# Fewer waits in ScalarE's queue, and epsilon added to the layer norms' variances by POOL instead of DVE

### What does this kernel compute?

```python
def _ln(x, w, b):
    mu = jnp.mean(x, axis=-1, keepdims=True)
    var = jnp.mean(jnp.square(x - mu), axis=-1, keepdims=True)
    return (x - mu) * jax.lax.rsqrt(var + EPS) * w + b
...
ln_out = _ln(hidden_states, ln_w, ln_b)
q = _fp8_linear_pertensor(ln_out, wq, wq_scale, q_in_scale).reshape(b, s, g, hpg, d)
q = _ln(q, qln_w, qln_b)
k = _fp8_linear_pertensor(ln_out, wk, wk_scale, k_in_scale).reshape(b, s, g, d)
k = _ln(k, kln_w, kln_b)
v = _fp8_linear_pertensor(ln_out, wv, wv_scale, v_in_scale).reshape(b, s, g, d)
core = _gqa(q, k, v).reshape(b, s, nh * d)
...
x = x + jnp.tanh(g_xattn[0]) * _L0_xattn_ref(_layernorm(x, axis=-1), ctx_2048, ...)
x = x + jnp.tanh(g_ffn[0]) * _L0_ffn_ref(_layernorm(x, axis=-1), ...)
```

### Which lines change?

On ScalarE, `copy_q` and `square_q` no longer wait twice for the same projection, `copy_q` no longer waits for the transposes of the cross-attention queries two steps back, and `exp_self` no longer waits for `d_rl` of two steps back; ScalarE's loop has 309 instructions instead of 318. On DVE, `statistics` ends with the aggregation, and the wait for it and the addition of epsilon are gone. On POOL, `root` adds epsilon, waits for its own result, and then takes the root.

```diff
--- before.py
+++ after.py
@@ -184,7 +184,7 @@
         fr_st, fr_var, fr_rs, fr_sub, fr_z1, fr_z2, fr_T, fr_ya, fr_yd, fr_q, fr_xq, fr_xk = (sem("fr_" + n) for n in (
             "st", "var", "rs", "sub", "z1", "z2", "T", "ya", "yd", "q", "xq", "xk"))
         ctx_lo_done = sem("ctx_lo_done")
-        fr_map = sem("fr_map")
+        fr_map, fr_ve, ta_ve = sem("fr_map"), sem("fr_ve"), sem("ta_ve")
 
         ta_st, ta_var, ta_rs, ta_sub, ta_z, ta_T, ta_hi, ta_lo = (sem("ta_" + n) for n in ("st", "var", "rs", "sub", "z", "T", "hi", "lo"))
 
@@ -683,16 +683,17 @@
                     return A0[:, :].rearrange("p (t k d) -> p t k d", k=2, d=D)
 
                 def square_q(n, p, t):
-                    done(act, (mm_q0, mm_q1)[t], n)
                     if t == 0:
                         done(act, d_ssq, n - 2)
+                    else:
+                        done(act, mm_q1, n)
                     o, u = q_tile(t)
                     nc.scalar.activation(sq[:, p, u, :], o, ACT.Square).then_inc((a_q0, a_sq1)[t], 1)
 
                 def copy_q(n, p, t):
-                    done(act, (mm_q0, mm_q1)[t], n)
                     if t == 0:
-                        done(act, mm_qT, n - 2); done(act, mm_qxT, n - 2)
+                        done(act, mm_q0, n)
+                        done(act, mm_qT, n - 2)
                     o, u = q_tile(t)
                     last = nc.scalar.activation(raw[:, p, u, :], o, ACT.Copy)
                     if t == 1:
@@ -736,7 +737,6 @@
                     o, s, r = (S1, d_m0, a_e0) if h == 0 else (S0, d_m1, a_e1)
                     done(act, s, n)
                     if h == 0:
-                        done(act, d_rl, n - 2)
                         done(act, d_pl, n - 2)
                     for t in range(ST):
                         j = h * ST + t
@@ -905,7 +905,7 @@
                 held[0] = (held[0] + 1) % HOLDS
                 nc.vector.memset(hold_cell[:, held[0]:held[0] + 1], 0.0)
 
-            def statistics(first, bst, mv, ve, seen, s, svar):
+            def statistics(first, bst, mv, seen, s, svar):
 
                 for t in range(ST):
                     last = nc.vector.bn_stats(bst[:, t, :], first(t))
@@ -914,17 +914,15 @@
                 hold()
                 for t in range(ST):
                     last = nc.vector.bn_aggr(mv[:, t, :], bst[:, t, :])
-                last.then_inc(s, 1)
-                dve.wait_ge(s, seen + 2)
-                nc.vector.scalar_tensor_tensor(ve[:, :], mv[:, :, 1], 1.0, epst[:, :], ALU.mult, ALU.add).then_inc(svar, 1)
+                last.then_inc(svar, 1)
 
             def front1(fb):
-                statistics(lambda t: tile(xs, fb * ST + t), bst, mv, ve, fb * 4, fr_st, fr_var)
+                statistics(lambda t: tile(xs, fb * ST + t), bst, mv, fb * 2, fr_st, fr_var)
 
             def front2_stats(fb):
                 done(dve, fr_z1, fb)
                 hold()
-                statistics(lambda t: z[:, t, :], bst, mv, ve, fb * 4 + 2, fr_st, fr_var)
+                statistics(lambda t: z[:, t, :], bst, mv, fb * 2 + 1, fr_st, fr_var)
 
             def front_scale(fb):
 
@@ -949,7 +947,7 @@
             def tail1(tb):
                 done(dve, d_x1, tb)
                 hold()
-                statistics(lambda t: tile(xs, tb * ST + t), bst2, mv2, ve2, tb * 2, ta_st, ta_var)
+                statistics(lambda t: tile(xs, tb * ST + t), bst2, mv2, tb, ta_st, ta_var)
 
             def tail_low(tb, bank=A1):
                 done(dve, ta_hi, tb)
@@ -1345,6 +1343,11 @@
             def rsqrt(dst, src, n):
                 return nc.gpsimd.tensor_tensor(dst, src, mhalf[:, 0:n], ALU.pow)
 
+            def root(rs, ve, mv, s, k):
+                nc.gpsimd.tensor_tensor(ve[:, :], mv[:, :, 1], epst[:, :], ALU.add).then_inc(s, 1)
+                pool.wait_ge(s, k + 1)
+                return rsqrt(rs[:, :], ve[:, :], ST)
+
             def normalise(dst, src, mv, rs, s_rs, s_sub, s_done, k):
 
                 nc.gpsimd.tensor_tensor(dst, src, mv[:, :, 0:1].to_broadcast([P, ST, H]), ALU.subtract).then_inc(s_sub, 1)
@@ -1360,12 +1363,12 @@
 
                 done(pool, fr_T, fb - 1)
                 pool.wait_ge(fr_var, fb * 2 + k + 1)
-                rsqrt(rs[:, :], ve[:, :], ST).then_inc(fr_rs, 1)
+                root(rs, ve, mv, fr_ve, fb * 2 + k).then_inc(fr_rs, 1)
                 normalise(z[:, :, :], tiles(fb * ST) if k == 0 else z[:, :, :], mv, rs, fr_rs, fr_sub, (fr_z1, fr_z2)[k], fb * 2 + k)
 
             def tail(tb):
                 done(pool, ta_var, tb)
-                rsqrt(rs2[:, :], ve2[:, :], ST).then_inc(ta_rs, 1)
+                root(rs2, ve2, mv2, ta_ve, tb).then_inc(ta_rs, 1)
                 normalise(zf[:, :, :], tiles(tb * ST), mv2, rs2, ta_rs, ta_sub, ta_z, tb)
 
             def prepare(k):
```

### What did one profiled run look like?

One profiled execution on the slowest core, in us unless ns is written; L12 is line 12 of the kernel. 1 busy time (PEld: TensorE's weight loads), 2 busy tenths in 40 slices (PEclk: granted clock), 3 DMA queues, 4 the chain that ended last, 5 costly groups with the idle time before them and its releaser, 6 DMA issues.

```text
span 1046.5 us, 21090 instructions
## 1 busy us (share of the span) xinstructions
PE 940.7 (90%) x6752; PEld 675.3 (65%) x6752; DVE 762.4 (73%) x1612; ACT 761.6 (73%) x2396; POOL 704.9 (67%) x533
## 2 busy tenths in 40 slices
PE   0366899999998999999999899899976999999998
PEld 0354677777776777777778678777742555555554
DVE  8898889878887897888788788788855753333333
ACT  3486899989998998998999799899963432222221
POOL 4597888879887887979789788798832322222222
PEclk9796899999999999999999999999988999999999
DMA  9324242322322323323223223223345100000000
GB/s 246 102 79 118 40 76 52 76 52 50 75 50 51 75 50 60 67 50 76 50 50 75 51 50 75 51 55 71 73 90 141 57 1 21 1 20 0 20 0 20
DMA packets 183295, 63.37 MB, mean 61 GB/s; under 512 B 167248, under 2 KB 180912, under 8 KB 183232
## 3 DMA queue, kind: packets, MB, share of 16 engines
q1 hardware_dynamic: 179120, 60.62, 26.6%
q0 software_dynamic: 4112, 2.10, 1.5%
HBM read 20.76 MB, written 2.10 MB: 22 GB/s over the span
## 4 chain that ended last, share of the span: by engine, by line
PE 56%; issue 19%; DVE 10%; ACT 6%; POOL 6%; DMA 1%; SPq 1%; ACTq 0%; POOLq 0%; DVEq 0%
PE S L426 10%; PE A L329 7%; PE A L330 6%; POOL pT L1458 5%; PE T L397 5%; PE S L414 4%; PE JB L456 4%; PE VB L321 3%; PE VB L323 2%; PE VB L322 2%; PE T L447 2%; ACT zq L637 1%; DVE zq L935 1%; PE T L321 1%; PE T L323 1%
## 5 line engine op out<-in xcount | busy, mean ns | idle before, releaser
L1346 POOL TENSOR_TENSOR rstd<-var,mhalf 128x8 f32<-128x8 f32 (+1 forms) x128 | 192.5, 1520 | 104.1 <-DVE var L1054 103.4
L329 PE MATMUL A<-w_hi,xq 128*128 128x256 f16 (+1 forms) x1024 | 191.5, 253 | 36.8 <-DVE v_lo L1028 20.6
L330 PE MATMUL A<-w_lo,xq 128*128 128x256 f16 (+1 forms) x1024 | 191.3, 253 | 0.0
L1458 POOL TENSOR_TENSOR pT<-zq,pT 128x512 f16<-128x512 f32 (+1 forms) x56 | 65.3, 1166 | 181.4 <-ACT pT L865 173.8
L1040 DVE TENSOR_SCALAR qT<-T,qmap 128x512 f32<-128x512 f32 x128 | 103.3, 808 | 71.3 <-PE T L397 71.1
L426 PE MATMUL S<-kT,qT 128*128 128x256 f32 x512 | 142.9, 404 | 7.9 <-ACT kT L731 5.6
L870 ACT ACTIVATE qT<-A 128x512 f32<-128x512 f32 (+1 forms) x56 | 33.4, 596 | 151.8 <-PE A L323 151.8
L1012 DVE TENSOR_REDUCE nmx<-S 128x2 f32<-128x512 f32 (+1 forms) x192 | 115.0, 599 | 30.8 <-PE S L426 27.7
L329 PEld LDWEIGHTS A<-w_hi,xq 128*128 128x128 f16 x1024 | 103.7, 101 | 47.7 <-issue 31.3
L743 ACT ACTIVATE prob<-S,nmx 128x256 f32<-128x256 f32 x256 | 119.4, 481 | 15.8 <-DVE nmx L1012 15.3
L1408 POOL TENSOR_TENSOR raw<-raw,rstd 128x1024 f32<-128x1024 f32 x64 | 126.3, 1974 | 0.0
(11 more groups left out here) (187 smaller groups left out, 2615.7 us busy)
## 6 DMA issues: line engine op xcount, KB each, us to landing
stage<-wallT SPq DMA_DIRECT2D x8, 1024.0 KB, 5.2
wp<-wpT POOLq DMA_DIRECT2D x1, 2048.0 KB, 31.0
out<-v_lo SPq DMA_DIRECT2D x8, 256.0 KB, 2.2
xs<-x SPq DMA_DIRECT2D x1, 1792.0 KB, 21.5
pT<-psrc SPq DMA_TRANSPOSE x64, 4.9
sq<-w2s SPq DMA_DIRECT2D x7, 128.0 KB, 3.1
sq<-w1T SPq DMA_DIRECT2D x3, 256.0 KB, 3.2
sq<-w3T SPq DMA_DIRECT2D x3, 256.0 KB, 3.2
```

The lines of the kernel that those rows point to most:

```text
L329: nc.tensor.matmul(o, l, w_hi[:, c, col:col + n], start=(c == 0), stop=False)
L330: last = nc.tensor.matmul(o, l, w_lo[:, c, col:col + n], start=False, stop=(c == HC - 1))
L1346: return nc.gpsimd.tensor_tensor(dst, src, mhalf[:, 0:n], ALU.pow)
L1458: nc.gpsimd.tensor_tensor(a_lo[0:n, j % 3, :], act_b[0:n, j % 2, :], a_hi[0:n, j % 3, :], ALU.subtract).then_inc(f_alo, 1)
```

### How fast was the old version?

| | us |
|---|---|
| median of 3 executions | 1050.33 (1049.42 to 1050.43) |
| the profiled execution: its time, and its span | 1048.3, 1046.5 |
| TensorE (PE) busy | 940.7 (90%) |
| DVE busy | 762.4 (73%) |
| ScalarE (ACT) busy | 761.6 (73%) |
| POOL busy | 704.9 (67%) |

### Faster or slower?

New time over old: 0.9742, so faster.

The changed kernel takes 1022.85 us (1021.81 to 1023.28, 4 executions), the kernel before in the same comparison 1049.88 us: ratio 0.9742, 95% interval 0.9725 to 0.9759, 27 us less. The forecast was 1047.8 us in a range from 1041 to 1053 us.

A forecast was written before the change was run, and what follows sets the result against it. The prediction took TensorE to bound the loop over batches; 2.5 us off DVE, 0.5 us for the steady steps' waits and 0.5 us lost on POOL summed to 2.5 us, so 1047.8 us, range 1041 to 1053 us.

The forecast's parts named there:

- A loop that still jumps back over more than 300 instructions keeps its 3 us: Restart of ScalarE's loop: about 3.0 us idle, six times, 17.8 us in all, expected to stay with 309 instructions.
- Should the loop start again without its 3 us, the time would be about 1031 us: Rival on the near side: the shorter ScalarE loop restarts without its wait, about 1031 us; one chance in ten.
- The waits removed in the steady steps are worth 0 to 1 us: Waits cut from ScalarE's queue are hidden in steady steps, since TensorE sets the pace: 0 to 1 us.
- Taking the addition off DVE gives 2.5 us and costs 0.5 us on POOL: Epsilon addition: 2.5 us gained off DVE, about 0.5 us lost on POOL for the two additions at the start.
- the long addition that the forecast rested on: DVE's epsilon addition, 1.83 us in one batch beside POOL's multiplication of prob, 0.28 us in the next; 1.3 us gain there.
- At worst POOL passes 0.7 us of each addition on, and the time is 1056.6 us: Strongest way to slower: POOL, full in a batch's first two steps, delays the normalised queries TensorE transposes by 0.7 us each.

The follow-up runs named there:

- all eight kernels: Kernel before, changed kernel, each half alone, changed kernel with 32 or 128 increments ahead of ScalarE's loop, kernel before with 64 (1050.15 us) or 241 (1057.26 us).
- ScalarE's half alone: Only the cuts in copy_q, square_q and exp_self, made to the kernel before, with epsilon left on DVE: 1020.63 us, ratio 0.9726.

### Why was the prediction wrong?

**The outcome and its cause.** The change took 27 us off (1049.88 to 1022.85 us), because ScalarE's loop over batches, cut by 9 instructions and begun 6 earlier, came to lie so that it no longer has to be fetched anew at each jump back. Before, each of the six jumps back came with five fetches of 8 KB, spread over the pass, and with 3.0 us in which ScalarE had nothing to run; one fetch lay in these 3.0 us, and TensorE waited up to 2.9 us for ScalarE. After, there is neither. That it is the place of the loop in the instruction stream, and the fetches that go with it, and not the shorter queue, is shown by the changed kernel itself: with 32 idle instructions put ahead of the loop it took 1045.49 us and 46 fetches, with 128 of them 1021.99 us and 17 fetches, with none 1022.85 us and 16. ScalarE's cuts alone took 1020.63 us, so the move of epsilon has no part in the gain. By how much a loop may be moved is inferred: all eight kernels fit a rule by which it must lie within three blocks of 128 places.

**A loop that still jumps back over more than 300 instructions keeps its 3 us.** This step failed, and it held nearly all of the result. The wait had been seen and rightly read as the largest cost outside TensorE's own work (17.8 us of ScalarE, 17.1 us of TensorE behind it), but it was taken as a price of any long jump. The profile had a sign of another cause: 46 packets in the instruction queue, and five of them again in every batch, though the loop's instructions are the same each time. The changed kernel does with 16. A loop that is fetched again for every batch can stop being so when it moves or shrinks. The Trainium skill, "Runtime: NRT & Kernel Launch", section "Instruction fetch mechanics", says that a taken branch whose target lies outside the window of two pages that is loaded forces a fetch of the target before the engine goes on. The 3.0 us at each jump of the kernel before, with a packet of the instruction queue inside them (between 496 and 498 us, in the wait that ends at 497.84 us), agree with that. The same section of the Trainium skill has the fetches in blocks of 16 KiB, 256 instructions; here the packets move 8 KB, and a move by 128 instructions brought the good place back.

**Should the loop start again without its 3 us, the time would be about 1031 us.** The rival was named, with one chance in ten, but its price was too small. With the changed kernel's own queues, the restarts cost 1045.49 - 1022.85 = 22.6 us, 3.8 us each, while ScalarE's wait in the slower of the two was 16.9 us. The term left out is the clock: behind one restart of the kernel before TensorE ran about 3.5 us at 1.2 GHz, and over a batch the granted clock was 0.98 against 1.00. The same 6752 matmuls kept TensorE busy 6.0 us longer with the restarts (the first row) than without them (the second), and 16.9 + 6.0 = 22.9 us is the 22.6 us nearly:

```profile
PE 939.4 (90%) x6752; PEld 672.3 (64%) x6752; DVE 753.4 (72%) x1586; ACT 762.9 (73%) x2396; POOL 707.3 (68%) x559
PE 933.4 (92%) x6752; PEld 666.5 (65%) x6752; DVE 751.3 (74%) x1586; ACT 761.7 (75%) x2396; POOL 707.5 (69%) x559
```

The price of such a gap is its length and the slow stretch behind it.

**The waits removed in the steady steps are worth 0 to 1 us.** Right, as far as it was measured. With the restarts present and epsilon on POOL in both, the queue with the waits took 1045.75 us and the one without them (and with 32 idle instructions ahead of the loop) 1045.49 us, 0.3 us apart, less than either varies.

**Taking the addition off DVE gives 2.5 us and costs 0.5 us on POOL.** Near in size under the restarts, and void without them. Alone, the move of epsilon gave 3.6 us (ratio 0.9959, interval 0.9943 to 0.9975), against a forecast of 2.0 us. The kernel before had two long additions in its profile, of 1.83 and 1.82 us; of the first five passes of the loop, the two with them took 89.63 and 89.24 us, the three others 88.06 to 88.39 us. With the addition moved, four of these five took 88.22 to 88.30 us, and one 86.81 us, at a granted clock of 1.00 instead of 0.98, which the forecast did not have. With ScalarE's waits alone cut, the addition on DVE never took longer than 0.64 us, against 1.83 us at its worst before (durations of the addition in ns, minimum, median and maximum, first the kernel with ScalarE's half alone, then the whole change):

```profile
L919 DVE SCALAR_TENSOR_TENSOR ve<-mv,epst x26: 160/634/641, 4.7 to 796.6; 128x2 f32<-128x2 f32 x26
```

```profile
L1347 POOL TENSOR_TENSOR ve<-mv,epst x26: 188/194/199, 4.7 to 797.8; 128x2 f32<-128x2 f32 x26
```

So the long addition that the forecast rested on came in the kernels with the restarts, and not in the one without them that still had the addition on DVE. It ran beside POOL's multiplication; that the restarts shifted it there is a reading of these rows, and no run tests it by itself. Once they are gone, the move gives nothing: ScalarE's half alone took 1020.63 us and the whole change 1022.85 us, in separate comparisons whose intervals overlap (0.9709 to 0.9743 and 0.9725 to 0.9759).

**At worst POOL passes 0.7 us of each addition on, and the time is 1056.6 us.** Too high: the addition takes 0.19 us on POOL, and the root starts about 0.3 us after the addition does. But POOL did come onto the path. Its share of the chain that ended last rose from 6%, before and with ScalarE's half alone, to 18%, and TensorE's waits for the normalised tile went from 2.7 us with ScalarE's half alone to 4.6 us with the whole change, in seven waits each:

```profile
PEld A L337 <- POOL z L1353: 2.7, 7, 0.4
```

```profile
PEld A L337 <- POOL z L1356: 4.6, 7, 0.7
```

That is in line with the 2 us between these two kernels.

### What carries over to other kernels?

Where an engine waits for nothing at the head of its loop, once in every iteration, compare the packets of the instruction queue with the iterations: a fixed number for each means that the loop is being loaded anew, and then some instructions more or fewer, in the loop or ahead of it, can decide over the whole wait (here 32 over 22.6 us of 1045). Price such a gap with the slow clock of TensorE behind it, not by its length alone. And before crediting an edit elsewhere in a kernel, look whether it moved a loop: a change that only adds or removes instructions ahead of one can win or lose as much as this.

### What did the hardware show that was not expected?

- 32 idle instructions on ScalarE, ahead of an unchanged loop and in idle time, cost 22.6 us (1022.85 to 1045.49 us); 128 cost nothing that can be measured (1021.99 us).
- A pass through ScalarE's loop in the kernel before fetched five packets of 8 KB, some 128 of its places apart while it ran, and each restart held the engine 2.8 to 3.0 us. In the changed kernel the loop was not fetched again: between 235 and 735 us the instruction queue moved one packet in all, so TensorE's loop of 673 instructions was not fetched again either. The loops of DVE and POOL, with 240 and 92 instructions in the kernel before, show no such wait.
- The same addition of 128x2 values took DVE 0.16 to 1.83 us in the kernel before, and POOL 0.19 to 0.20 us in the changed one.
